# Rows scattered to their expert ahead of a second mixture, and casts moved ahead in the first

## The diff under test

Second mixture: the last attention writes each token's row (256 features, then two choices, two weights, two targets) into one of eight buffers, and scatters the whole row to its expert's place in a new DRAM array `rows1`, once per choice. The second mixture loads these places with plain DMAs. VectorE finds the weight and the target token from the row's last columns. `z1`, the table and its gathers are gone. The array `rows1` (8 * 656 rows of 262 values) is filled with zeros in the head attention; fills of the padding of `z1` and `out` (1,024 rows each) are gone. Slots without a token are left out of the final scatter by a bound. The last attention's 16 steps are all unrolled (12 before, and a loop of one turn).

First mixture: the casts of the next pair's weights come at the beginning of a pair on VectorE, each behind its expert's first products, instead of behind `lower`. The part of `mine_of` that needs an earlier store to have landed becomes `places`, which runs one pair later.

```diff
 # head attention, SyncE
+            view = k.rows1.rearrange("(p c) w -> p c w", p=P)
+            sp.dma_start(view, bc(k.zeros[:, 0:ROW1].unsqueeze(1), view.shape)).then_inc(S("rows1_set"), 16)
 # first mixture, VectorE
             def mine_of(m, v, lap):
                 dve.wait_ge(S(f"m0_x{v}"), lap * 16 + 16)
-                dve.wait_ge(S(f"m0_stored{v}"), (lap + 1) * 16 * SC)
...
+            def places(m, v, lap):
                 dve.wait_ge(S("m0_found"), m + 1)
+                dve.wait_ge(S(f"m0_stored{v}"), (lap + 1) * 16 * SC)
                 dve.tensor_tensor(target[:, v], found[:, v, :, 1], k.spare[:], ALU.add).then_inc(S("m0_target"), 1)
...
+                    for m, u, v in both:
+                        dve.wait_ge(S("m0_h"), m + 1)
+                        cast(u, (v + 2) % TURN, i * 2 + v // 2 + 1)
                     for m, u, v in both:
                         dve.wait_ge(S("m0_sg"), m + 1)
                         dve.tensor_tensor(hf[:, u], sg[:, u], bank[B_H + u][:, CAP0:2 * CAP0], ALU.mult).then_inc(S("m0_hf"), 1)
...
                     for m, u, v in both:
+                        places(m, v, i)
+                    for m, u, v in both:
                         lower(m + 2, u)
-                    for m, u, v in both:
-                        cast(u, (v + 2) % TURN, i * 2 + v // 2 + 1)
 # last attention
-        DEPTH, FIRST, TURN = 6, 12, 4
+        DEPTH, FIRST, TURN = 6, TILES, 8
-                    sp.dma_start(k.z1[bass.ts(r.t, P), :], z3[:, r.par]).then_inc(S(f"la_stored{r.par}"), 16)
...
-                            pool.indirect_dma_start(out=k.table1, out_offset=bass.IndirectOffsetOnAxis(ap=to[:, pr.par, t, n:n + 1], axis=0),
-                                                    in_=pay[:, pr.par, t, n, :], in_offset=None, bounds_check=E1 * STRIDE1 - 1,
+                            pool.indirect_dma_start(out=k.rows1,
+                                                    out_offset=bass.IndirectOffsetOnAxis(ap=to[:, pr.const % (ROWS // 2), t, n:n + 1], axis=0),
+                                                    in_=row[:, (2 * pr.const + t) % ROWS], in_offset=None, bounds_check=E1 * STRIDE1 - 1,
 # second mixture, SyncE
+                    for r in range(ROUNDS):
+                        of = rows_of[x_.t, 2 * r * P:min(2 * r + 2, SC - 1) * P]
+                        sp.dma_start(x[:, x_.par, 2 * r:min(2 * r + 2, SC - 1)], of.rearrange("(c p) w -> p c w", p=P)
+                                     ).then_inc(S(f"m1_x{x_.par}_{r}"), 16)
+                    sp.dma_start(x[0:LAST, x_.par, SC - 1], rows_of[x_.t, (SC - 1) * P:(SC - 1) * P + LAST]
+                                 ).then_inc(S(f"m1_x{x_.par}_{ROUNDS - 1}"), 16)
...
-                    sp.dma_start(slots[:, x_.par], table_rows[x_.t]).then_inc(S(f"m1_slots{x_.par}"), 16)
 # second mixture, GpSimd
-                    for c in range(SC):
-                        n = rows(c)
-                        pool.indirect_dma_start(out=x[0:n, x_.par, c, :], out_offset=None, in_=k.z1,
-                                                in_offset=bass.IndirectOffsetOnAxis(ap=slots[0:n, x_.par, c, 0:1], axis=0)
-                                                ).then_inc(S(f"m1_x{x_.par}_{c // 2}"), 16)
 # second mixture, VectorE, behind the fourth of an expert's six results
+            def mine_of(x_):
+                ...
+                dve.tensor_scalar(mine[:, 0, :, 0:K1], x[:, x_.par, :, CHOICES1], k.iota_e[:, bass.ds(x_.t, 1)], None, ALU.is_equal
+                                  ).then_inc(S("m1_mine"), 1)
...
+                dve.tensor_reduce(found[:, x_.par], mine[:, 1].rearrange("p c (w n) -> p c w n", w=2), AX.X, ALU.add
+                                  ).then_inc(S("m1_found"), 1)
+                x_.made(dve, S("m1_found"))
+                dve.tensor_tensor(target[:, x_.par], found[:, x_.par, :, 1], k.spare1[:], ALU.add).then_inc(S("m1_target"), 1)
```

More of the change, by code:

```diff
@@ L28 @@
 E1, K1, CAP1, I1 = 8, 2, 641, 1024
-STRIDE1 = 768
+STRIDE1 = 656
 SLOTS1 = 644
+ROW1 = D + 3 * K1
+CHOICES1, WEIGHTS1, TARGETS1 = (slice(D + n * K1, D + (n + 1) * K1) for n in range(3))
 FC1 = I1 // P
@@ L168, in allocate @@
     k.trash1 = sb("trash1", [P, 1], F32)
-    k.ids = sb("ids", [P, TILES], U32)
+    k.target1 = sb("target1", [P, TILES], F32)
+    k.spare1 = sb("spare1", [P, -(-SLOTS1 // P)], F32)
     k.stats = sb("stats", [P, 2, 6], F32)
@@ L189, in allocate @@
     k.rows0 = nc.dram_tensor("rows0", (E0 * CAP0, ROW), F32).ap()
-    k.table1 = nc.dram_tensor("table1", (E1 * STRIDE1 + P, 2), U32).ap()
-    k.z1 = nc.dram_tensor("z1", (TOKENS + PAD, D), F32).ap()
+    k.rows1 = nc.dram_tensor("rows1", (E1 * STRIDE1, ROW1), F32).ap()
     k.shares = nc.dram_tensor("shares", (TOKENS * K0 + PAD0, D), F32).ap()
@@ L225, in _ @@
                                pattern=[[1, P]], channel_multiplier=-1)
-            pool.iota(k.ids[:], pattern=[[P, TILES]], base=0, channel_multiplier=1)
+            pool.iota(k.target1[:], pattern=[[P, TILES]], base=-TOKENS, channel_multiplier=1,
+                      allow_small_or_imprecise_dtypes=True)
+            pool.iota(k.spare1[:], pattern=[[P, -(-SLOTS1 // P)]], base=TOKENS, channel_multiplier=1,
+                      allow_small_or_imprecise_dtypes=True)
             pool.iota(rowi[:], pattern=[[0, 1]], base=0, channel_multiplier=1).then_inc(S("iotas"), 1)
@@ L229, in _ @@
                       allow_small_or_imprecise_dtypes=True).then_inc(S("iotas"), 1)
-            pool.iota(rows1[:], pattern=[[1, n1]], base=0, channel_multiplier=n1).then_inc(S("iotas"), 1)
             for out, base, step, mult in ((k.iota_e, 0, 1, 0), (k.pidx, 0, 0, 1), (k.trash0, E0 * CAP0, 0, 1),
@@ L242, in _ @@
         def _(dve):
-            dve.wait_ge(S("iotas"), 3)
+            dve.wait_ge(S("iotas"), 2)
             dve.tensor_scalar(in_group[:], rowi[:], QROWS - 1, None, ALU.bitwise_and).then_inc(S("group_made"), 1)
@@ L250, in _ @@
                               in_group_f[:, 0:1], MASKED, ALU.is_lt, ALU.mult)
-            dve.memset(k.init1[:].bitcast(F32), 0.0).then_inc(S("init_zero"), 1)
-            dve.tensor_scalar(low1[:], rows1[:], PAD - 1, None, ALU.bitwise_and).then_inc(S("low_made"), 1)
             dve.tensor_scalar(k.of_head_i[:], rowi[:], HEAD.bit_length() - 1, QV - 1, ALU.logical_shift_right,
                               ALU.bitwise_and).then_inc(S("low_made"), 1)
-            dve.wait_ge(S("init_zero"), 1)
-            dve.wait_ge(S("low_made"), 2)
-            dve.tensor_scalar(k.init1[:, :, 0], low1[:], float(TOKENS), None, ALU.add).then_inc(S("init_made"), 1)
+            dve.wait_ge(S("low_made"), 1)
             for o in range(QV):
@@ L297, in _ @@
             sp.dma_start(k.shared_bf[:], k.io["shared"]).then_inc(S("weights_loaded"), 16)
+            sp.wait_ge(S("init_made"), QV)
             view = k.rows0.rearrange("(p c) w -> p c w", p=P)
@@ L302, in _ @@
                 sp.dma_start(part, bc(k.zeros[:, 0:ROW].unsqueeze(1), part.shape)).then_inc(S("rows0_set"), 16)
-            sp.wait_ge(S("tables_set"), 16)
         @block.tensor
@@ L850, in _ @@
             sp.wait_ge(S("setup_done"), 2)
-            for rows in (k.z1[TOKENS:, :], k.out[TOKENS:, :]):
-                view = rows.rearrange("(c p) d -> p c d", p=P)
-                sp.dma_start(view, bc(k.zeros[:, 0:D].unsqueeze(1), view.shape)).then_inc(S("zero_rows_set"), 16)
             view = k.shares[0:TOKENS * K0, :].rearrange("(p c w) d -> p c (w d)", p=P, w=2)
@@ L859, in _ @@
             sp.wait_ge(S("rows0_set"), 64)
-            sp.wait_ge(S("zero_rows_set"), 96)
+            sp.wait_ge(S("zero_rows_set"), 64)
+            view = k.rows1.rearrange("(p c) w -> p c w", p=P)
+            sp.dma_start(view, bc(k.zeros[:, 0:ROW1].unsqueeze(1), view.shape)).then_inc(S("rows1_set"), 16)
+            sp.wait_ge(S("rows1_set"), 16)
 def first_mixture(k):
@@ L1183, in last_attention @@
         sb = lambda n, s, d: k.sb("la_" + n, s, d, ctx)
+        ROWS = 8
         bank = k.bank
@@ L1191, in last_attention @@
         pT = sb("pT", [P, 2, P], F32)
-        z3, z3T = sb("z3", [P, 2, D], F32), sb("z3T", [P, 2, KD, P], F32)
+        row, z3T = sb("row", [P, ROWS, ROW1], F32), sb("z3T", [P, 2, KD, P], F32)
         base = sb("base", [P, 2, D], F32)
@@ L1203, in last_attention @@
         wsum, wr = sb("wsum", [P, 2, 1], F32), sb("wr", [P, 2, 1], F32)
-        to, pay = sb("to", [P, 2, 2, K1], U32), sb("pay", [P, 2, 2, K1, 2], U32)
+        to = sb("to", [P, ROWS // 2, 2, K1], U32)
         B_ZT, B_QK, B_V, B_S, B_PT, B_O, B_Z3T, B_R = range(8)
         LOGITS, RANKS = slice(0, 2 * E1), slice(2 * E1, 4 * E1)
-        DEPTH, FIRST, TURN = 6, 12, 4
+        DEPTH, FIRST, TURN = 6, TILES, 8
         scale = D ** -0.5
@@ L1225, in body @@
                 if r := at(5):
-                    r.made(sp, S("la_z3"))
-                    sp.dma_start(k.z1[bass.ts(r.t, P), :], z3[:, r.par]).then_inc(S(f"la_stored{r.par}"), 16)
```

(94 more changed lines are left out.)

7 lines of the change are left out of this document (removed).

## The program it belongs to

```python
h = tok_attention(x)                                  # 2048 tokens of 256 features
h = h + head_attention(layernorm(h))
h = h + moe0(layernorm(h))    # 32 experts, top 4, capacity 256 rows, plus a shared expert
h = h + attention(layernorm(h))
xf = layernorm(h)                                     # second mixture, on x = xf
k_probs, k_idx = top_k(softmax(xf @ router_w.T), 2)   # 8 experts
k_probs = k_probs / sum(k_probs)
rank = number of earlier rows with the same expert
keep = rank < 641
buf[k_idx, rank] = xf[token]                          # [8, 641, 256], kept rows only
out_buf = silu(buf @ w1) @ w2                         # 256 -> 1024 -> 256
return h + xf + sum(k_probs * out_buf[k_idx, rank])
```

## The kernel as it stood

| what | value |
|---|---|
| time, median of 3 | 710.13 us (709.75 to 711.97) |
| the profiled execution's own time | 712.84 us |
| its span, first to last instruction | 710.0 us |
| mean granted TensorE clock | 0.919 |
| TensorE busy | 586.0 us (83%) |
| VectorE busy | 482.2 us (68%) |
| ScalarE busy | 370.3 us (52%) |
| GpSimd busy | 327.3 us (46%) |

### One profiled run, no edit

How to read it: one execution, slowest core, us unless ns; L and a number is a source line. 1 busy time by engine, 2 the same in 40 slices (tenths; PEclk the granted TensorE clock), 3 DMA queues, 4 the chain that set the end, 5 groups by cost and what they waited for, 6 DMA issues and landing times.

```text
span 710.0 us, 15776 instructions
## 1 busy us (share of the span) xinstructions
PE 586.0 (83%) x4993; PEld 511.3 (72%) x4993; DVE 482.2 (68%) x1556; ACT 370.3 (52%) x918; POOL 327.3 (46%) x340
## 2 busy tenths in 40 slices
PE   6789999999984577609988840899999999999993
PEld 5567777777753476508877720799999999999993
DVE  4854999999978768726889971466574846657461
ACT  4558888888861256603444320556282745628250
POOL 2210355554556336621376775425565456455504
PEclk9999999999975979958999955699999999999998
DMA  8997111000000356745457212143636345362502
GB/s 290 349 384 306 33 45 38 23 8 11 13 13 10 103 150 196 209 154 210 158 128 128 83 46 82 53 134 46 160 57 150 119 74 170 43 159 51 97 8 30
DMA packets 55879, 80.24 MB, mean 113 GB/s; under 512 B 14502, under 2 KB 44418, under 8 KB 53776
## 3 DMA queue, kind: packets, MB, share of 16 engines
q1 hardware_dynamic: 41744, 62.41, 28.4%
q0 software_dynamic: 14080, 17.15, 11.8%
HBM read 44.03 MB, written 42.32 MB: 122 GB/s over the span
## 4 chain that ended last, share of the span: by engine, by line
PE 56%; DVE 16%; issue 11%; DMA 6%; POOL 5%; ACT 4%; POOLq 1%; DVEq 1%; ACTq 0%; SPq 0%
PE psum L1657 17%; PE psum L1681 16%; DMA la_ac<-shares 3%; PE psum L449 2%; PE psum L542 2%; PE psum L468 2%; PE psum L1278 2%; PE psum L1696 2%; PE psum L1002 2%; POOL table L1539 1%; DMA shares<-m_yw,m_target 1%; PE psum L477 1%; PE psum L495 1%; DVE ha_q L785 1%; ACT ha_probs L571 1%
## 5 line engine op out<-in xcount | busy, mean ns | idle before, releaser
L1635 POOL DMA_INDIRECT out<-m_yw,m_slots x48 | 73.6, 1533 | 95.1 <-DVE m_yw L1791 83.1
L1681 PE MATMUL psum<-m_w2h,m_hh 128*128 128x256 f32 x320 | 92.4, 289 | 0.0
L820 POOL DMA_INDIRECT rows<-ha_row,ha_to x64 | 65.9, 1030 | 55.6 <-DVE ha_row L723 37.5
L1681 PE MATMUL psum<-m_w2h,m_hl 128*128 128x256 f32 x320 | 90.1, 281 | 0.0
L1681 PE MATMUL psum<-m_w2l,m_hh 128*128 128x256 f32 x320 | 89.8, 281 | 0.0
L1799 DVE TENSOR_TENSOR m_hl<-m_hf,m_hh 128x644 fp32r<-128x644 f32 x64 | 53.0, 828 | 40.7 <-ACT m_hh L1745 38.8
L1739 ACT ACTIVATE m_hf<-psum 128x644 f32<-128x644 f32 x64 | 45.1, 704 | 65.3 <-PE psum L1657 65.2
L571 ACT ACTIVATE ha_probs<-psum,ha_shift 128x128 f32<-128x128 f32 x256 | 73.6, 383 | 9.2 <-DVE ha_shift L648 9.0
L1624 POOL DMA_INDIRECT m_x<-z,m_slots x48 | 56.8, 1183 | 45.7 <-DMA m_slots<-table 33.2
L1681 PEld LDWEIGHTS psum<-m_w2h,m_hh 128*128 128x128 f32 x320 | 60.4, 189 | 1.5 <-DVE m_hl L1799 1.4
L1681 PEld LDWEIGHTS psum<-m_w2l,m_hh 128*128 128x128 f32 x320 | 60.3, 189 | 0.0
(11 more groups left out here) (271 smaller groups left out, 1558.7 us busy)
## 6 DMA issues: line engine op xcount, KB each, us to landing
raw<-in_w SPq DMA_DIRECT2D x16, 1024.0 KB, 5.0
rows<-zeros SPq DMA_DIRECT2D x4, 2176.0 KB, 19.0
shares<-zeros SPq DMA_DIRECT2D x4, 2048.0 KB, 17.1
la_ac<-shares SPq DMA_DIRECT2D x16, 512.0 KB, 4.8
m_x<-rows SPq DMA_DIRECT2D x20, 272.0 KB, 3.5
m_raw<-in_moe SPq DMA_DIRECT2D x20, 192.0 KB
z<-la_z SPq DMA_DIRECT2D x16, 128.0 KB, 3.5
out<-la_base SPq DMA_DIRECT2D x16, 128.0 KB
```

The source lines that it names most:

```text
L820: pool.indirect_dma_start(out=k.rows0, out_offset=bass.IndirectOffsetOnAxis(ap=to[:, t.quad, n:n + 1], axis=0), in_=row[:, t.quad], in_off ...
L1635: pool.indirect_dma_start(out=k.out, out_offset=bass.IndirectOffsetOnAxis(ap=slots[0:n, c_.par, c, 0:1], axis=0), in_=yw[0:n, c, :], in_of ...
L1681: mm = pe.matmul(bank[B_Y + c % 2][0:n, 0:D], part[:, f, c * P:c * P + n], w[:, f], start=f == 0 and j == 0, stop=f == FC1 - 1 and j == 2)
```

## Expected

TensorE was taken to set the second mixture's time, with the removed gathers beside its path except at the handover. 710.1 - 5 (handover) - 4 (first mixture) = 701 us, between 693 and 708.

## Timing with the edit

The edit saved 1.4% of the run time.

The changed kernel takes 701.41 us (699.64 to 701.72), the kernel before 711.05 us in the same comparison: a ratio of 0.9857, 95% interval 0.9825 to 0.9888, faster by about 10 us. The profiled execution's own time is 699.64 us, its span 697.9 us.

What follows compares the result with a forecast made beforehand.

Steps and rivals of the forecast that it cites:

- 5 us at the handover: Start of the second mixture: plain loads replace table and gathers, 14.3 us to the first product become 9.3, saving 5 us.
- 4 us in the first mixture: Loop of eight pairs: 13.3 us of overlapping TensorE and VectorE waits go, about 4 us net gained.
- Loading and turning: Handover: a plain load lands in 3.5 us, then some 5 us for three rounds of turning and splitting.
- a last scatter that now carries whole rows: Handover: the last attention's final scatter, now of whole rows, takes about 0.8 us more.
- The other gathers lie beside the path: Second mixture: 48 gathers removed from GpSimd and small VectorE operations added change no time, except at the handover.
- two thirds come back: First mixture: casts ahead of products m_hf bring back two thirds of 13.3 us of waits, about 4 us net gained.
- the last attention swaps one store per tile for wider scatters, and I count nothing: Last attention: one store per tile goes and scatters get wider; no change of time counted.
- The rival: 716 us: casts delay pairs' products, about 8 us, wide scatters slow loads 3 us, against 5 saved; chance of slower 0.09.

## Afterwards

### Why the prediction's time held, and which of its terms did not

The forecast was 701 us (693 to 708) from two gains, 5 us at the handover and 4 us in the first mixture; measured were 701.41. The sum is right, several of its terms are not.

**The main cause: the handover between last attention and second mixture.** Before, TensorE stood still from the landing of the last scatter while a table was loaded, GpSimd gathered the rows one gather per 1.25 us, and each round of transposes waited for its gathers: 14.3 us to the first product. With plain loads it is 8.0 us, a gain of 6.4 us. With gathers put back for the first two experts alone (places known, no table) it was 11.7 us. So of the 6.4 us some 3.7 are the gathers' and 2.6 the table's. The kernel then took 704.1 us, 0.9915 of before (0.9891 to 0.9940) instead of 0.9857 (0.9825 to 0.9888): 2.7 us more by the medians, and 1.4 and 2.0 us more than two other variants with plain loads in the same comparison, so the whole time shows less than the stage.

The forecast left 9.3 us of the 14.3, in three terms. Loading and turning were well sized (3.5 and 5 us; 3.1 and 4.85 measured). The mis-sized term is the 0.8 us more for "a last scatter that now carries whole rows"; no run shows it. From the end of the last scatter's issue to its landing, whole rows took 1.7 to 2.0 us (five traces), 8 bytes per row in the otherwise changed kernel 1.6 us, and the scatters of the old code 3.1 and 2.8 us. So the width costs at most 0.4 us, and against the kernel before the last scatter lands 0.8 to 1.1 us sooner, which counts in the last attention.

**The other gathers lie beside the path: right.** 59 us of GpSimd work went, and the products from first to last take 249.2 us before and 249.4 after; TensorE waits 1.0 us in both.

**The first mixture: 4 us forecast, about 3 measured.** The step was that two waits go (7.2 us of TensorE for casts, 6.1 of VectorE for stores) and two thirds come back, because the casts now stand ahead of the products m_hf. Both waits did go. Of TensorE's waits all came back: it waits for the low parts 12.4 us instead of 5.1, as each pair's product on VectorE stands behind two casts, which in turn wait 4.8 us for the first products and 4.8 us for weights to land. Still there is a gain: alone in the kernel before, the new order gave 0.9959 of its time (0.9940 to 0.9979); taken out of the changed kernel, it cost about 3 us. The stage took 61.0 us before, 59.1 after and 58.8 with the new order alone, and TensorE was busy in it for 37.4, 36.2 and 36.0 us. So the size was near, but the gain is not where the forecast had it, in TensorE's waits (12.3 us for casts and low parts together before, 12.4 after); what shortens the stage is only in part placed.

**The step that failed: "the last attention swaps one store per tile for wider scatters, and I count nothing".** It takes 2.5 us less: 120.8 us with its old code and 118.3 with the new, in two traces with the same first mixture; four further traces with whole rows scattered lie at 117.7 to 118.5. (The trace before, 123.7 us, has 2.9 us more, of which 2.3 are waits of VectorE for loads of the shares; whether that is chance, one trace does not show.) No one part of the change accounts for it: with the store put back the stage took 117.9 us, with the loop of one turn 118.4, with scatters of 8 bytes 117.1. The store and the 8 bytes together, and the number of buffers, were not tried.

Where the 2.5 us lie is in part visible. 1.4 us are behind the last normalised tile: 0.8 from the end of the last scatter's issue to its landing (2.8 and 2.0 us), and 0.4 at one of eight scatters that follow each other on GpSimd, which the second mixture's first subtraction on VectorE, 2.29 us long, holds (2.80 and 2.38 us). With the old code it is the last but one, with the new the last; the added clearing of a tile on VectorE stands ahead of the subtraction, but that this moves the meeting was not tried by itself. The other 1.2 us are ahead of that tile: 0.4 are VectorE's wait for the first load of the shares (3.9 and 3.5 us), the rest is not placed. Loads of the shares land in 3.6 to 3.9 us (medians of five variants of the changed kernel) where they took 4.6 to 4.8. But the late ones are those behind the first scatters (6.0 us, 4.3 ahead of them), and in the trace of 120.8 us no engine waits for these. So they do not explain the 2.5 us; what makes them land earlier stays open.

**A term that was missing: the end.** From the last product to the end of the program it takes 11.6 and 11.9 us with the old code and 12.6 to 12.9 with the new, about 1 us lost. It lies behind the issue of the last scatter: 7.05 us from there to the end before, 8.03 after. It is not the amount written: with rows left out, so that all results were beyond the bound, the end was 12.7 us as well. Whether it is the bound or the target's new place was not tried.

So the forecast had 5 + 4 = 9 us, and the stages show 6.4 + 3 + 2.5 - 1 = 10.9, against 9.6 between the medians: the errors partly cancel, and that the sum came out within half a microsecond is in part luck. The missing microsecond is not placed; the first 250 us, where only fills and setup differ, end between 250.1 and 254.2 us in the traces. Of the time gained, about 7 us come from the second mixture's change with the last attention's (0.9857 / 0.9959 of 711 us) and about 3 from the first's. The rival was 716 us, through casts that delay each pair by a microsecond and wide scatters that slow the last attention's loads. The first half of it came: TensorE waits 7.3 us more for the low parts, 0.9 us a pair. But the 7.2 us of waiting for casts that went pay for it, and the loads got faster.

### What to carry to other kernels

Work that an engine off the path does ahead of need is free, here most of 59 us; the same work at a stage's start, where every engine waits for its first piece, costs time: 3.7 us here for the gathers of the first expert. Look for gathers and index tables at such starts first, and let the earlier stage put the data in place. Moving an operation ahead on an in-order engine trades the wait that it ends for the waits of what now stands behind it, so count both. And compare stages over several traces before explaining a few microseconds: a stage whose code was the same in two kernels differed by 2.9 us.

### What the runs showed of the hardware

- A long operation of VectorE holds up a scatter's issue on GpSimd. The subtraction of two 128x2048 tiles takes 2.29 us; a scatter issued during it takes 2.38 to 2.80 us instead of 0.97, and in all eight traces ends 0.85 or 0.84 us after the subtraction does. On this the Trainium skill, "SBUF — State Buffer", section "Who interferes with whom", says that a VectorE instruction with two inputs in SBUF contends with a GpSimd instruction that reads SBUF; the traces agree.
- In the changed kernel the width of a scattered piece, 8 or 1,048 bytes for 128 rows, shows neither in its landing (2.7 and 2.6 us) nor, beyond 1.2 us of 118, in the stage around it. The 8-byte scatters of the kernel before landed in 4.1 us, beside loads of the shares that landed in 5.9 us from the first scatter on; that is not settled by the width.
- TensorE starts the second mixture at the lower of its clocks in both kernels, 1.2 of 2.4 GHz (granted 0.50 from 425 to 449 us before, when it was busy 3.5 of 24 us, and from 428 to 436 us after): groups of four products of 322 columns take 1.27 us for the first 5.5 us of products, then 0.75. The earlier start of the stage did not change this.
